# A decoder layer with a 128-step delta-rule scan: norms on other engines, another order of early products, context and residual products moved around the second norm

### What is the reference?

```python
x = x + attn(layernorm(x))      # attn(a) = a + scan_out @ w_out + b_out
x = x + xattn(layernorm(x), ctx, ctx, mask)
x = x + ffn(layernorm(x))       # 8 experts, top 2, and a shared one

# inside attn, 16 heads of 8 channels:
normed = layernorm(x) * ln_g + ln_b          # so two norms, one behind the other
q, k, v, beta = split(normed @ w_qkvb + b_qkvb); beta = sigmoid(beta); k = k / norm(k)
def step(S, (q_t, k_t, v_t, beta_t)):        # S is 8 x 8 per batch and head
    S = S + outer(beta_t * (v_t - S @ k_t), k_t)
    return S, S @ q_t
# inside xattn: hq = q @ Wq ; hk = ctx @ Wk ; hv = ctx @ Wv ; out = gated softmax(..) hv @ Wo + q
# "context products" below: hk, hv folded with Wo, and a table of positions times Wr
```

### Which lines change?

- The inverse roots of the first two norms are a root on ScalarE (in place) and a reciprocal on VectorE.
- TensorE runs ten products of a tile of ones ahead of its first real one.
- Half of the beta projection goes behind the turning of k, and VectorE adds biases and sets constants in another order.
- The context products are spread otherwise over the scan; one is beside the last output block and two lie around the turning of the first queries, in banks 7 and 5.
- Five tokens instead of 8 are left to VectorE at the scan's end; the last block is split into two (109 to 117, 117 to 123).
- The residual is added in PSUM by products with the identity; the second norm reads PSUM, the groups go one after the other, and ScalarE copies the sums to `xs` (`keep_x2`).

```diff
-        CTX_PARTS = (7, 14, 22, 30, 38, 46, 53, len(CTX_UNITS))
-        LAST = 8
-        BLOCKS = [(max(0, 16 * m - 3), min(16 * m + 13, T - LAST)) for m in range(NC)]
-        OUT_BANKS = (0, 1)
+        BESIDE_LAST = 55
+        LATE_BANKS = (7, 5)
+        LATE = len(CTX_UNITS) - len(LATE_BANKS)
+        CTX_PARTS = (11, 18, 27, 35, 43, 50, 53, BESIDE_LAST)
+        LAST = 5
+        BLOCKS = [(max(0, 16 * m - 3), 16 * m + 13) for m in range(NC - 1)] + [(109, 117), (117, T - LAST)]
+        NB = len(BLOCKS)
+        WARM_UP, WARM_UP_BANK = 10, 6
+        OUT_BANKS = (0, 1, 0, 1, 0, 1, 0, 4, 2)
...
+            def ctx_bank(i):
+                return CTX_BANK + i % 3 if i < LATE else LATE_BANKS[i - LATE]
...GpSimd
-                nc.gpsimd.tensor_tensor(lnr[:, h, :, :].rearrange("p a b -> p (a b)"),
-                                        lnv[:, h, :, :].rearrange("p a b -> p (a b)"),
-                                        neg_half[:, :], ALU.pow).then_inc(lnr_ready, 1)
-            for i in range(2):
-                inverse_roots(i, i)
-            pool.wait_ge(qn_ready, B)
+            pool.wait_ge(x2_kept, B // 2)
...ScalarE
+            def first_roots(h):
+                act.wait_ge(lnv_ready, 2 * h + 2)
+                nc.scalar.activation(lnv[:, h, :, :], lnv[:, h, :, :], ACT.Sqrt).then_inc(root_ready, 1)
+            def second_roots(g):
+                act.wait_ge(var_ready, g + 1)
+                nc.scalar.activation(var[:, g * GB:(g + 1) * GB], var[:, g * GB:(g + 1) * GB],
+                                     ACT.Sqrt).then_inc(root_ready, 1)
...
+            def keep_x2(g):
+                act.wait_ge(qn_ready, (g + 1) * GB)
+                for n in range(2 * g, 2 * g + 2):
+                    nc.scalar.activation(xs[:, 2 * n:2 * n + 2, :],
+                                         ps[:, X2_BANKS[n], 0:2 * C].rearrange("p (b c) -> p b c", b=2),
+                                         ACT.Copy).then_inc(x2_kept, 1)
             act.wait_ge(small_ready, 1)
+            second_roots(0)
+            ctx_out(LATE)
+            queries_out(0)
+            ctx_out(LATE + 1)
+            second_roots(1)
+            keep_x2(0)
             nc.scalar.activation(small[:, 5:6], small[:, 1:2], ACT.Exp)
-            queries_out(0)
             queries_out(1)
+            keep_x2(1)
...VectorE
+            def reciprocals(dst, src, n, ready):
+                dve.wait_ge(root_ready, n)
+                nc.vector.reciprocal(dst, src).then_inc(ready, 1)
...
-            for h in range(2):
-                with_bias(b_tok, B_TOK, 3, h, b_ps, b_ready)
+            with_bias(b_tok, B_TOK, 3, 0, b_ps, b_ready)
             dve.wait_ge(sq_ready, 1)
             squares_sum(0, SUB)
-            with_bias(v_tok, V_TOK, 2, 0, v_ps, v_ready)
+            with_bias(b_tok, B_TOK, 3, 1, b_ps, b_ready)
             inverse_norms(0, SUB, 1)
-            with_bias(v_tok, V_TOK, 2, 1, v_ps, v_ready)
+            for h in range(2):
+                with_bias(v_tok, V_TOK, 2, h, v_ps, v_ready)
...
             for g in range(NG):
                 b0, b1 = g * GB, (g + 1) * GB
-                dve.wait_ge(x2_ps, 2 * g + 2)
-                two = xs[:, b0:b1, :].rearrange("p (a b) c -> p a (b c)", a=2)
-                own(nc.vector.tensor_tensor(two, two, x2_rows(g), ALU.add))
-                settle()
-                stats(xs, b0, b1)
-                if g == 0:
-                    aggregate(b0, b1)
-                    variance(b0, b1)
-            normalise(qn, xs, 0, GB, 1, qn_ready)
-            aggregate(GB, B)
-            variance(GB, B)
-            normalise(qn, xs, GB, B, 2, qn_ready)
+                x2_stats(g)
+                aggregate(b0, b1)
+                variance(b0, b1)
+                reciprocals(rs[:, b0:b1], var[:, b0:b1], 3 + g, rs_ready)
+                x2_normalise(g)
...TensorE
             pe.wait_ge(ones_ready, 1)
+            for i in range(WARM_UP):
+                nc.tensor.matmul(ps[:, WARM_UP_BANK, 0:128], ones[:, :], ones[:, :], start=True, stop=True)
...
             project(1, K_TOK, k_ps)
-            project(3, B_TOK, b_ps)
+            project(3, B_TOK, b_ps, halves=(0,))
             pe.wait_ge(k_ready, 2)
             turn_channels(k_tok, K_SCAN, kS_ps)
+            project(3, B_TOK, b_ps, halves=(1,))
...
+            pe.wait_ge(ctxp_ev, BESIDE_LAST)
             outputs(NC - 1)
-            pe.wait_ge(att_ev, NC)
+            pe.wait_ge(base_ready, 1)
+            pe.wait_ge(att_ev, NC - 1)
+            for n in range(2):
+                residual(n, True)
+            ctx_project(BESIDE_LAST)
+            outputs(NB - 1)
+            pe.wait_ge(att_ev, NB)
...after the output projection
+            for n in range(2, 4):
+                residual(n, False).then_inc(x2_ps, 1)
...
+            ctx_project(LATE)
             queries(0)
+            ctx_project(LATE + 1)
...
             hq_project(0)
+            pe.wait_ge(ctxp_ev, len(CTX_UNITS))
             queries(1)
-            pe.wait_ge(ctxp_ev, len(CTX_UNITS))
             for s in range(STEPS):
+                if s == 1:
+                    pe.wait_ge(x2_kept, B // 2)
...
+                if s == 0:
+                    pe.wait_ge(x2_kept, GB // 2)
                 if s < NP:
                     positions(HALVES * s + 1)
```

More of the change, by code:

```diff
@@ L192, in layer @@
         rs_ready = sem("rs_ready")
+        root_ready = sem("root_ready")
         lnv_ready = sem("lnv_ready")
@@ L245, in layer @@
         x2_ps = sem("x2_ps")
+        x2_kept = sem("x2_kept")
         qn_ready = sem("qn_ready")
@@ L325, in layer, with x2_row @@
         ERR, READ, WRITE, STATE = 1, 2, 3, 4
-        K_TOK, B_TOK, V_TOK, Q_TOK = (2, 3), (4, 5), (6, 7), (2, 3)
+        K_TOK, B_TOK, V_TOK, Q_TOK = (2, 3), (4, 5), (6, 4), (2, 3)
         K_SCAN, B_SCAN, V_SCAN, Q_SCAN = (0, 1), (2, 3), (4, 6), (2, 3)
         X2_BANKS = (0, 1, 4, 6)
-        def x2_rows(g):
-            first, last = X2_BANKS[2 * g], X2_BANKS[2 * g + 1]
-            return ps[:, first:last + 1:last - first, 0:2 * C]
+        def x2_row(b):
+            return ps[:, X2_BANKS[b // 2], (b % 2) * C:(b % 2 + 1) * C]
+        def ctx_bank(i):
+            return CTX_BANK + i % 3 if i < LATE else LATE_BANKS[i - LATE]
         FOLDED = [i for i, unit in enumerate(CTX_UNITS) if unit[0] == "vo"][-1] + 1
@@ L632, in _ @@
                                             ALU.add).then_inc(base_ready, 1)
-            products(NC - 2)
-            products(NC - 1)
-            for i in range(2):
-                inverse_roots(i, i)
-            pool.wait_ge(qn_ready, B)
+            for m in range(NC - 2, NB):
+                products(m)
+            pool.wait_ge(x2_kept, B // 2)
             nc.gpsimd.tensor_tensor(xs[:, :, :], xs[:, :, :],
@@ L711, in ctx_out @@
                     nc.scalar.activation(Wr_s[:, 4 * h:4 * h + 4, :],
[L712 removed]
+                                         ps[:, ctx_bank(i), :].rearrange("p (q c) -> p q c", q=4),
                                          ACT.Copy).then_inc(ctxp_ev, 1)
@@ L715, in ctx_out @@
                     nc.scalar.activation(hr[:, 2 * h:2 * h + 2, :],
-                                         ps[:, CTX_BANK + i % 3, 0:2 * NPOS].rearrange("p (q r) -> p q r", q=2),
+                                         ps[:, ctx_bank(i), 0:2 * NPOS].rearrange("p (q r) -> p q r", q=2),
                                          ACT.Copy).then_inc(ctxp_ev, 1)
                 elif kind == "vo":
-                    nc.scalar.activation(VO[:, h, :], ps[:, CTX_BANK + i % 3, :], ACT.Copy).then_inc(ctxp_ev, 1)
+                    nc.scalar.activation(VO[:, h, :], ps[:, ctx_bank(i), :], ACT.Copy).then_inc(ctxp_ev, 1)
                 else:
-                    nc.scalar.activation(hvo[:, a, h, :], ps[0:J, CTX_BANK + i % 3, :], ACT.Copy).then_inc(ctxp_ev, 1)
+                    nc.scalar.activation(hvo[:, a, h, :], ps[0:J, ctx_bank(i), :], ACT.Copy).then_inc(ctxp_ev, 1)
             def ctx_part_out(part):
@@ L733, in _ @@
                                      scale=cols_s[:, 2 + m:3 + m]).then_inc(diag_ready, 1)
+            for h in range(2):
+                first_roots(h)
             act.wait_ge(bias_ps, 1)
@@ L817, in outputs_out @@
                 nc.scalar.activation(o_s[:, :, t0:t1],
-                                     ps[:, OUT_BANKS[m % 2], 0:(t1 - t0) * DH]
+                                     ps[:, OUT_BANKS[m], 0:(t1 - t0) * DH]
                                      .rearrange("p (t i) -> p i t", i=DH), ACT.Copy).then_inc(att_ev, 1)
@@ L832, in _ @@
             outputs_out(NC - 1)
+            nc.scalar.activation(small[:, 4:5], ones[:, 0:1], ACT.Sqrt)
+            ctx_out(BESIDE_LAST)
+            outputs_out(NB - 1)
             def queries_out(g):
@@ L1013, in _ @@
                 nc.vector.tensor_scalar(lnv[:, h, 1, :], v, LN_EPS, None, ALU.add).then_inc(lnv_ready, 1)
+            dve.wait_ge(ld["cols"], 16)
```

(74 more changed lines are left out.)

15 lines of the change are left out of this document (3 added, 12 removed).

### What does the profiler show before the change?

How to read it: one execution, slowest core, us unless ns; L and a number is a source line. 1 busy time by engine, 2 the same in 40 slices (tenths; PEclk the granted TensorE clock), 3 DMA queues, 4 the chain that set the end, 5 groups by cost and what they waited for, 6 DMA issues and landing times.

```text
span 308.7 us, 7265 instructions
## 1 busy us (share of the span) xinstructions
PE 276.3 (90%) x2548; PEld 190.0 (62%) x2548; DVE 212.9 (69%) x866; ACT 175.0 (57%) x515; POOL 190.2 (62%) x208
## 2 busy tenths in 40 slices
PE   2975949899999939978999999998899999999997
PEld 0874415764455825546777777787766348944496
DVE  5579999999999564587566666788575477333411
ACT  3269624568455403469998988887873553233300
POOL 3139898996995023179978877899940399038600
PEclk9999789999999977999999999999999999999999
DMA  7720000000020073787655565566110940194001
GB/s 222 292 71 0 1 1 0 4 0 0 1 68 3 0 200 120 242 264 208 198 151 184 172 204 169 146 191 161 49 37 14 246 118 0 28 266 122 0 2 34
DMA packets 29157, 32.33 MB, mean 105 GB/s; under 512 B 5632, under 2 KB 21312, under 8 KB 29120
## 3 DMA queue, kind: packets, MB, share of 16 engines
q1 hardware_dynamic: 28832, 31.80, 35.3%
q10 hardware_dynamic: 288, 0.07, 0.1%
HBM read 21.40 MB, written 10.45 MB: 103 GB/s over the span
## 4 chain that ended last, share of the span: by engine, by line
PE 60%; DVE 26%; ACT 5%; issue 4%; POOL 4%; DMA 1%; DVEq 0%; POOLq 0%
PE ps L1669 8%; PE ps L1617 7%; PE ps L1652 6%; PE ps L1654 6%; PE ps L1565 6%; DVE ps L1098 5%; PE ps L1544 5%; PE ps L1439 5%; DVE ps L1101 5%; PE ps L1585 5%; DVE ps L1090 4%; PE ps L1605 4%; DVE region L1107 4%; PE ps L1501 2%; PE ps L1463 2%
## 5 line engine op out<-in xcount | busy, mean ns | idle before, releaser
L876 ACT ACTIVATE region<-region,nmax 128x120 f32<-128x120 f32 x128 | 48.9, 384 | 6.1 <-DVE nmax L1193 5.9
L645 POOL TENSOR_TENSOR region<-region,maskadd 128x480 f32<-128x480 f32 x32 | 41.9, 1330 | 13.7 <-DMA region<-rel_rows 13.7
L681 POOL TENSOR_TENSOR region<-region,hvo 128x512 f32<-128x512 f32 x22 | 27.4, 1269 | 15.4 <-DMA hvo<-pw_rows 12.7
L1314 DVE TENSOR_TENSOR region<-hk,ps 128x512 f32<-128x512 f32 x28 | 19.2, 684 | 24.1 <-ACT hk L888 24.1
L1617 PE MATMUL ps<-hvo,region 120*128 120x128 f32 x256 | 33.6, 281 | 1.6 <-DVE region L1216 1.5
L660 POOL TENSOR_TENSOR region<-region,rden 128x480 f32<-128x480 f32 x32 | 32.0, 1000 | 2.5
L888 ACT ACTIVATE hk<-ps 128x512 f32<-128x512 f32 x28 | 16.7, 595 | 29.4 <-PE ps L1654 29.4
L1098 DVE TENSOR_REDUCE ps<-ps 128x8 f32<-128x96 f32 x128 | 33.1, 259 | 0.0
L1617 PEld LDWEIGHTS ps<-hvo,region 120*128 120x128 f32 x256 | 30.7, 191 | 3.9 <-DVE region L1216 2.4
L1101 DVE TENSOR_TENSOR ps<-region,ps 128x80 f32<-128x80 f32 x128 | 30.7, 240 | 0.4 <-POOL region L565 0.3
L857 ACT ACTIVATE region<-ps 128x302 f32<-128x302 f32 x64 | 23.0, 413 | 13.2 <-PE ps L1565 13.2
(11 more groups left out here) (164 smaller groups left out, 540.8 us busy)
## 6 DMA issues: line engine op xcount, KB each, us to landing
rel_rows<-region SPq DMA_DIRECT2D x32, 302.0 KB, 3.1
region<-rel_rows SPq DMA_DIRECT2D x64, 120.0 KB, 3.0
hvo<-pw_rows SPq DMA_DIRECT2D x8, 256.0 KB, 5.0
region<-in_W SPq DMA_DIRECT2D x2, 512.0 KB, 4.3
hvo<-pw_rows SPq DMA_DIRECT2D x4, 224.0 KB, 4.4
hvo<-pw_rows SPq DMA_DIRECT2D x4, 192.0 KB, 4.2
hvo<-pw_rows SPq DMA_DIRECT2D x4, 160.0 KB, 4.3
xs<-in_x SPq DMA_DIRECT2D x2, 256.0 KB, 3.5
```

Of the source, the lines that this page charges most:

```text
L645: nc.gpsimd.tensor_tensor(rel[:, m % 3, half, :, :].rearrange("p k (j b) -> p k j b", b=2), rel[:, m % 3, half, :, :].rearrange("p k (j b) ...
L876: ins = nc.scalar.activation(pbuf[:, k % 4, b, :], pbuf[:, k % 4, b, :], ACT.Exp, bias=nmax[:, c:c + 1], accum_out=rsum[:, c:c + 1])
```

### What were the times without the change?

| what | us |
|---|---|
| median of the runs | 309.49 |
| the profiled execution's own time / its span | 310.54 / 308.7 |
| span up to the first `write_terms` of the scan | 22.32 |
| last `next_state` of the scan ends | 103.15 |
| first product of the output projection | 105.24 |
| first query projection (`hq_project(0)`) | 115.13 |

### What was expected?

The prediction put all three changed places on the chain of waits, with VectorE's scan setting the time between them. 2.4 + 1.0 + 1.4 - 0.4 = 4.4 us, from 309.5 to 305.1; predicted 305.0 us, range 302.2 to 307.8.

### What happened to the run time?

The edit saved 0.98% of the run time.

The changed kernel takes 305.97 us, median of five runs (305.78 to 307.81), against 309.49, also of five. The ratio is 0.9902 with a 95% interval of 0.9885 to 0.9919: 1% faster. The profiled execution took 305.78 us, with a span of 304.0.

A forecast was written before the change was run, and what follows sets the result against it.

The forecast's parts named there:

- The start: Ahead of the scan: early products, no power, and half the beta projection moved together take 2.4 us off.
- The ten early products lift the clock: Ahead of the scan, TensorE's first projections: about 1.0 us off the first half and 0.5 off the second.
- going without the powers: First norm, ahead of the scan: without GpSimd's power the second half of z starts about 0.4 us sooner.
- Half of the beta projection moved: Ahead of the turning of k: 0.9 us no longer stands there, of which perhaps 0.5 reaches the scan.
- The scan's end: Output projection's wait: smaller blocks put TensorE ahead, five tokens take about 0.45 us each instead of 0.69; 1.0 us off.
- The second norm: Around the second norm: 1.4 us off, with about 0.4 given back by ScalarE's copies and table load.
- The addition goes, and root and reciprocal are shorter than the power: Second norm: the 0.69 us addition goes, root and reciprocal cost about 0.7 us less than the power; 1.4 us off.
- The late context products fit in idle time.: Around the second norm: the late context products fit in idle time; no gain or loss was put on them.
- ScalarE's copies and table load hold back the position evictions by 0.4 us: Behind the second norm: they stand ahead of ScalarE's first position evictions and give back about 0.4 us.
- The loop behind it keeps its rate.: Loop behind the second norm: its rate stays as it was, with no gain or loss.
- The other side: Scan waits for v fills, copies hold position products back 4 us: 310.5 us, within noise; slower by 2% given 0.02.

### Why was the prediction right in its total, and where it missed?

The main cause of the outcome is the shorter way from the scan's last step to the cross attention's queries, together with a start whose gain counts only beside it. With the scan's end and the second norm changed and the start left as it was, the kernel took 307.66 us against 309.5 (ratio 0.9939, 0.9916 to 0.9962): 1.8 of the 3.5 us. The start changed alone took 309.87 against 309.7 (ratio 0.9999): no gain that shows, though the interval, 0.9976 to 1.0022, allows up to 0.7 us. On top of the rest it brought the time from 307.66 to 305.97, the other 1.7 us by medians (about 1.1 by the two ratios). In the two traces the start holds 2.31 us of the 5.34 gained by the second group's queries, the scan's end 0.92, the second norm 1.90 and the scan 0.2. The forecast was 305.0 with 302.2 to 307.8; 305.97 was measured.

That the total came this near is in part luck. In the traces 5.34 us were gained by the second group's queries where 4.4 were forecast, 0.6 of them were given back in a stretch that was forecast to stay as it is, and the medians differ by 3.5.

**The start: 2.4 us were forecast, 2.31 stand in the trace.** The first step of the scan begins at 20.01 instead of 22.32.

- *The ten early products lift the clock, 1.5 us, and going without the powers brings 0.4.* Together 1.9 were forecast; the third bias addition on VectorE moved from 14.78 to 12.79, by 1.99. As two terms that add they were wrong. With the powers put back and the ones kept, the addition starts at 13.19, and the scan 0.39 later. With the roots and without the ones it starts at 13.07, and the scan 0.27 later. So either one, with the rest of the start, brings 1.6 to 1.7 us, and the second only 0.3 to 0.4. With neither it is 14.78, 15.06 and 15.45 in three executions, so the kernel before was profiled in the fastest of them. The forecast did not see that roots alone make the first projections fast: with the second half normalised earlier, the eight transposes run in one piece of 2.36 us and the projections begin at 9.96, not 10.44, where the kernel before paused 0.36 us between them. That this pause is the reason was not isolated, and neither was a lift of the clock: the granted clock reads 1.00 all through this stretch with and without the ones, and only the durations show the slow projections. The time without the ones was 307.2 us, 1.2 longer, more than the 0.27 us at the scan's start account for; the rest arose behind the norm and has no cause shown.
- *Half of the beta projection moved, 0.5 of its 0.9 us.* Mis-sized: from the third addition to the scan's first step it is 7.22 us and was 7.54, so 0.32. That holds VectorE's new order too.

**The scan's end: 1.0 us forecast, 0.92 measured.** Between the last state and the output projection it was 105.24 - 103.15 = 2.09 us and is 101.80 - 100.63 = 1.17. VectorE's tail of two instructions went from 0.69 to 0.49 us each, and ScalarE's eviction of the last block is again what the projection waits for, 0.30 us.

**The second norm: 1.4 less 0.4, so 1.0 net, forecast; 1.90 measured.** From the output projection to VectorE's first instruction on the second group's queries it was 15.77 us and is 13.87. Its steps one by one:

- *The addition goes, and root and reciprocal are shorter than the power: 1.4 us.* Right, and a little low. VectorE's first normalising instruction starts 5.85 us behind the start of the output projection, before 7.49: 1.64 us.
- *"The late context products fit in idle time."* So they do, but they were given no worth, and this is the step that missed with the largest effect. With them moved back beside the scan the kernel took 307.34 us instead of 305.97. The 1.64 us at the normalising instruction are there as well, but only 0.89 are left at the second group's queries: TensorE idled 1.52 us ahead of the query transposes, its granted clock fell during them and was 0.50 from 110 to 114 us instead of 1.00, and the first query projection took 2.05 us instead of 1.10, the 64 position products behind it 2.27 instead of 1.27. With the late products 1.90 us are gained there, so they are worth 1.01 in this stretch. The row that said so was there before the change: the first query projection took 2.05 us, and the granted clock was 0.50 in the four microseconds from 114 to 118. The forecast looked for a low clock at the start alone, and not at the norm.
- *ScalarE's copies and table load hold back the position evictions by 0.4 us.* No such loss is seen. The first of them starts at 114.16 instead of 119.47, 5.3 us earlier, in step with everything else, and 0.85 us behind the first position product where it was 1.35. The copies stand directly ahead of it, so a smaller loss is not ruled out.

**"The loop behind it keeps its rate."** True of the rate: a period is 6.4 us in both, and from the loop's entry to the end of the span it is 163.3 us in both. Left out was the way into the loop. It is 24.40 us from the queries to the loop before and 25.00 after, so 0.6 of the 5.34 us is given back. The loop's fill waits for a round trip through memory: scores stored as rows and fetched skewed. Between the end of its issue and GpSimd's first masking 2.63 us passed before, 3.36 after, and 4.07 with the start alone, whose gain of 1.7 us at the issue had shrunk to 0.3 at the masking. The Trainium skill, DMA: Bandwidth & Descriptors, section "Latency and other measured facts", says that access to HBM grows slower under high load, up to 2 us. No run here varied the load alone, so it is not shown that this is the reason.

Two theories of the give-back were tried. That TensorE's low clock ahead of the loop (0.62 and 0.53 at 138 to 142 us) takes it fell as the main cause: with the start alone and two filling products there the clock was 1.00, the loop was entered when it was in the kernel before (145.39 us), and the kernel took 309.45. That the late arrival of the first fetch takes it fits the direction of some traces. With the fetch ordered ahead of one more store, its issue ended 0.4 us nearer to the queries in the changed kernel and the way into the loop shrank from 25.00 to 24.60 us, but the time stayed at 306.22 against 305.97. In the kernel before, the same edit made masking start 1.0 us sooner and the loop no sooner. So it is open why the start alone shows no gain by medians. That the profiled executions differ by 4.7 us and the medians by 3.5 is the choice of execution: the profiled one of the kernel before lies 1.05 above its median, that of the changed one 0.19 below.

**The other side.** That the scan waits for its v fills and the copies hold the positions back, to 310.5, did not come about: the scan takes 100.63 - 20.01 = 80.6 us, before 80.8.

### What carries over to other kernels?

Where a chain of short dependent products runs at half of the known rate, read the granted clock of the few microseconds around it and what TensorE did just before; independent work from a busy stage, moved into those pauses, can be worth as much as a step that is shortened (here 1.0 us in the traces for two products that were needed anyway). Two changes that cure the same slowness do not add, and a run that leaves one of them out shows little for either (here 0.28 and 0.40 us at a point where both bring 1.99); to size them, leave out both as well. A gain ahead of a stage with a long memory round trip counts only if the round trip starts and arrives earlier too, so follow a gain from milestone to milestone, and run each part alone and left out: by medians the parts here do not add up.

### What did the runs show of the hardware?

- The same 32 records of the first projections, behind the same or nearly the same instructions, took 5.20, 5.41 and 5.87 us in three executions, and the scan started up to 0.67 us later for it.
- Behind a pause of TensorE of 1.52 us, during a burst of 1.43 us, the granted clock fell from 1.00 to 0.50, and the query projection behind it took 2.05 us instead of 1.10; with two more products beside it and 0.66 us in place of the 1.52 it stayed at 1.00.
- A fetch of the same rows, issued within 1.78 to 1.84 us, arrived between 2.63 and 4.35 us behind the end of its issue.
- A table load on ScalarE took 1.28 us (111.55 to 112.83), and the next activation followed at 112.84. The Trainium skill, ScalarE: Activation LUTs, section "What ACT_TABLE_LOAD costs", has about 1.28 us for the load, with which this row agrees, and a drain of about as much again, which does not show in it.
- A power of -0.5 on GpSimd took 1.04 us for 4 elements a partition and 3.24 for two of 8; root and reciprocal of 4 took 0.21 and 0.18.
